# A product moved to GpSimd for two batches, an earlier TensorE warm-up, and a new order on every engine

### What is the reference?

```python
V = X @ Wv
K = exp(X @ Wk)
S = cumsum(K * V, axis=1) / (cumsum(K, axis=1) + 1e-6)   # "kv sum" over "key sum"
O = S * sigmoid(X @ Wq)
x = layernorm(X + O @ Wc)

rw = softmax(x.mean(axis=1) @ Wr + br)            # one routing per sequence
top-2 experts of 8, weights = softmax of their two rw
h = gelu(x @ W1[e] + b1[e])                        # 128 -> 512
out = sum over the two experts of w_e * (h @ W2[e] + b2[e])
x = layernorm(layernorm_gamma_beta(out + x))
```

### What was edited?

- For batches 1 and 2 the product of kv sum and inverse key sum is made by POOL (`divide_sums`), and VectorE multiplies it by the gate in one step (`attend_pooled`). The other batches keep `gate_kv` and `attend` on VectorE.
- The warm-up matmuls read a constant one that the program's preamble writes, not the tile `ones` that VectorE sets, and there are 6 of them, not 7. TensorE no longer waits for `const_ok`.
- The load of the columns of Wv and Wq is issued by SyncE, second in its queue, and no more by ScalarE.
- The lists of steps of TensorE, ScalarE, VectorE and POOL have a new order. The bridges have 7 matmuls, not 8.

```diff
-    WARM = 7
+    WARM = 6
     R = 4
+    POOL_PRODUCT = (1, 2)
...
+        one = nc.const_aps.tensor(1.0, (128, 1), F32)
...
             sp.dma_start(xt[:, 0:S], xt_d[:, 0:S]).then_inc(in_xt[0], 16)
+            sp.dma_start(wkvqc[:, D:3 * D], wkvqc_d[:, D:3 * D]).then_inc(in_vq, 16)
             sp.dma_start(xt[:, S:2 * S], xt_d[:, S:2 * S]).then_inc(in_xt[1], 16)
...
-                    pe.matmul(to, ones[:, 0:128], ones[:, 0:D], start=True, stop=True)
+                    pe.matmul(to, one.to_broadcast([128, 128]), one.to_broadcast([128, D]), start=True, stop=True)
...
+            def attend_pooled(b):
+
+                dve.wait_ge(quotient_ok, POOL_PRODUCT.index(b) + 1)
+                dve.wait_ge(q_tanh_ok, pieces(b))
+                nc.vector.scalar_tensor_tensor(out=o_t[b % R][:, :], in0=cols(q_tanh, b), scalar=1.0,
+                                               in1=kv_gate[b % R][:, :], op0=ALU.add, op1=ALU.mult).then_inc(o_t_ok, 1)
+
...
+            def divide_sums(b):
+                pool.wait_ge(kv_sum_ok, b + 1)
+                pool.wait_ge(k_inv_ok, b + 1)
+                nc.gpsimd.tensor_tensor(kv_gate[b % R][:, :], kv_sum[b % R][:, :], k_inv[b % R][:, :],
+                                        ALU.mult).then_inc(quotient_ok, 1)
```

The head of VectorE's list, from batch 1 on:

```diff
             sum_keys(1)
-            sum_kv(1)
             add_x(0)
             pair_stats(0, res1[0], 0, res1_ok, 1)
-            gate_kv(1)
             add_eps(0, 0)
             negate_mean(0, 0)
+            invert_keys(1)
             halve_br()
-            invert_keys(1)
-            attend(1)
             sum_keys(2)
+            sum_kv(1)
             sum_kv(2)
-            add_x(1)
             add_br(0)
             sort_logits(0)
             find_experts(0)
+            attend_pooled(1)
+            sum_kv(3)
+            sum_keys(3)
+            add_x(1)
```

The end of TensorE's list and of POOL's:

```diff
             up(7, 0, 0)
-            up(7, 0, 1)
             down(6, 0)
             down(6, 1)
+            up(7, 0, 1)
             up(7, 1, 0)
...
+            add_beta(7)
+            power(2, 2)
...
             power(2, 6)
             shift_mean(2, 6)
-            add_beta(7)
```

More of the change, by code:

```diff
@@ L154, in attention_free_moe_block @@
         kv_gate_ok = sem("kv_gate_ok")
+        quotient_ok = sem("quotient_ok")
         o_t_ok = sem("o_t_ok")
@@ L396, in down_last @@
                 mm.then_inc(last_out_in_ps[k][t], 1)
-            pe.wait_ge(const_ok, 1)
             keep_warm(WARM, warm_ps)
             project_first(0, 0, k_in_ps)
+            project_first(0, 2, q_in_ps)
             project_first(0, 1, v_in_ps)
-            project_first(0, 2, q_in_ps)
             project_first(1, 1, v_in_ps)
+            project_first(1, 2, q_in_ps)
             project_first(1, 0, k_in_ps)
-            project_first(1, 2, q_in_ps)
             project_v(1)
             project_k(1)
+            attn_out(0)
+            project_v(2)
+            project_k(2)
+            project_k(3)
+            bridge_attention(1, 3)
+            transpose_x1(0)
+            bridge_attention(1, 2)
+            router(0)
+            project_v(3)
             project_q(1)
-            attn_out(0)
-            project_k(2)
+            attn_out(1)
             project_q(2)
             project_q(3)
[L413 to L420, removed]
+            bridge_attention(2, 2)
+            up(0, 0, 0)
+            up(0, 1, 0)
             transpose_x1(1)
+            up(0, 0, 1)
+            router(1)
             attn_out(2)
[L423 to L426, removed]
             up(0, 1, 1)
@@ L433, in _ @@
             router(2)
+            attn_out(4)
             up(1, 0, 1)
             up(1, 1, 0)
-            attn_out(4)
             up(1, 1, 1)
@@ L439, in _ @@
             transpose_x1(3)
-            down(1, 1)
[L441 to L446, removed]
+            up(2, 0, 0)
+            router(3)
+            up(2, 1, 0)
+            transpose_x1(4)
+            attn_out(5)
+            up(2, 1, 1)
+            router(4)
+            up(2, 0, 1)
+            down(1, 1)
             down(2, 0)
-            transpose_x1(4)
+            transpose_x1(5)
             up(3, 0, 0)
[L450 to L453, removed]
             router(5)
             attn_out(6)
+            up(3, 0, 1)
+            up(3, 1, 0)
             up(3, 1, 1)
+            up(4, 0, 0)
             down(2, 1)
+            transpose_x1(6)
             down(3, 0)
+            router(6)
             attn_out(7)
-            transpose_x1(6)
-            up(4, 0, 0)
-            router(6)
+            up(4, 0, 1)
             up(4, 1, 0)
-            up(4, 1, 1)
-            up(4, 0, 1)
             down(3, 1)
@@ L470, in _ @@
             up(5, 0, 1)
+            up(4, 1, 1)
             down(4, 0)
@@ L588, in _ @@
             copy_v(0)
+            tanh_q(1)
             copy_v(1)
+            copy_v(2)
             exp_k(1)
             exp_k(2)
-            tanh_q(1)
-            copy_v(2)
+            exp_k(3)
+            norm1(0)
+            exp_k(4)
+            evacuate_x1t(0)
+            load_gelu()
+            router_tanh8(0)
+            copy_v(3)
+            copy_v(4)
             tanh_q(2)
             tanh_q(3)
[L596 to L600, removed]
             tanh_q(4)
             norm1(1)
-            copy_v(3)
-            copy_v(4)
-            router_tanh8(0)
             evacuate_x1t(1)
@@ L609, in _ @@
             gelu(0, 1, 0)
-            gelu(0, 1, 1)
             router_tanh8(1)
             router_tanh2(0)
+            gelu(0, 1, 1)
             norm1(2)
@@ L615, in _ @@
             gelu(1, 0, 0)
+            router_tanh8(2)
             gelu(1, 0, 1)
-            router_tanh8(2)
-            router_tanh2(1)
             gelu(1, 1, 0)
@@ L622, in _ @@
             evacuate_x1t(3)
+            norm1(4)
+            gelu(2, 0, 0)
+            router_tanh2(1)
+            router_tanh2(2)
+            evacuate_x1t(4)
             router_tanh8(3)
-            gelu(2, 0, 0)
-            router_tanh2(2)
             gelu(2, 0, 1)
+            norm1(5)
+            router_tanh8(4)
+            evacuate_x1t(5)
             gelu(2, 1, 0)
-            norm1(4)
             gelu(2, 1, 1)
-            evacuate_x1t(4)
-            norm1(5)
             gelu(3, 0, 0)
-            evacuate_x1t(5)
-            router_tanh8(4)
             gelu(3, 0, 1)
             norm2(0)
+            norm1(6)
+            router_tanh8(5)
             gelu(3, 1, 0)
-            norm1(6)
+            router_tanh2(3)
+            evacuate_x1t(6)
             gelu(3, 1, 1)
-            evacuate_x1t(6)
-            router_tanh2(3)
+            norm2(1)
             gelu(4, 0, 0)
-            router_tanh8(5)
-            norm2(1)
+            gelu(4, 0, 1)
             norm1(7)
             router_tanh8(6)
-            gelu(4, 0, 1)
+            evacuate_x1t(7)
+            norm2(2)
+            gelu(4, 1, 0)
+            router_tanh8(7)
             router_tanh2(4)
-            evacuate_x1t(7)
-            router_tanh2(5)
-            gelu(4, 1, 0)
             gelu(4, 1, 1)
-            norm2(2)
             gelu(5, 0, 0)
             gelu(5, 0, 1)
-            router_tanh8(7)
             norm3(0)
+            norm3(1)
             norm2(3)
-            norm3(1)
+            router_tanh2(5)
             gelu(5, 1, 0)
+            router_tanh2(6)
             gelu(5, 1, 1)
+            router_tanh2(7)
+            norm3(2)
             gelu(6, 0, 0)
+            gelu(6, 0, 1)
             norm2(4)
-            router_tanh2(6)
-            router_tanh2(7)
-            gelu(6, 0, 1)
             gelu(6, 1, 0)
-            norm3(2)
             gelu(6, 1, 1)
-            norm2(5)
             norm3(3)
             gelu(7, 0, 0)
+            norm2(5)
             norm3(4)
@@ L711, in gate_kv @@
                                                op1=ALU.mult).then_inc(kv_gate_ok, 1)
+            def attend_pooled(b):
[3 more added lines that the diff above has]
+                                               in1=kv_gate[b % R][:, :], op0=ALU.add, op1=ALU.mult).then_inc(o_t_ok, 1)
             def attend(b):
-                dve.wait_ge(kv_gate_ok, b + 1)
+                dve.wait_ge(kv_gate_ok, b + 1 - sum(p < b for p in POOL_PRODUCT))
                 dve.wait_ge(k_inv_ok, b + 1)
@@ L936, in _ @@
             find_experts(0)
+            attend_pooled(1)
+            sum_kv(3)
+            sum_keys(3)
+            add_x(1)
+            exp_denominator(0)
             pair_stats(0, res1[1], 1, res1_ok, 2)
+            negate_mean(0, 1)
             add_eps(0, 1)
-            gate_kv(2)
-            negate_mean(0, 1)
             invert_keys(2)
-            attend(2)
-            sum_keys(3)
             invert_keys(3)
-            add_x(2)
-            exp_denominator(0)
-            sum_kv(3)
+            attend_pooled(2)
@@ L948, in _ @@
+            sum_keys(4)
+            gate_kv(3)
             add_br(1)
-            pair_stats(0, res1[2], 2, res1_ok, 3)
```

(271 more changed lines are left out.)

32 lines of the change are left out of this document (2 added, 30 removed).

### What did one profiled run look like?

How to read it: one execution, slowest core, us unless ns; L and a number is a source line. 1 busy time by engine, 2 the same in 40 slices (tenths; PEclk the granted TensorE clock), 3 DMA queues, 4 the chain that set the end, 5 groups by cost and what they waited for, 6 DMA issues and landing times.

```text
span 88.9 us, 1988 instructions
## 1 busy us (share of the span) xinstructions
PE 81.2 (91%) x508; PEld 70.9 (80%) x508; DVE 71.3 (80%) x264; ACT 60.7 (68%) x162; POOL 43.2 (49%) x77
## 2 busy tenths in 40 slices
PE   4999999989999999999999999999999999997500
PEld 4976446568899899989989998899999989988400
DVE  1039999999999999999999968959366587398890
ACT  0515637977873697079793785986895978999730
POOL 0006062078234436661835807376869776957400
PEclk9999999999999999999999999999999999999997
DMA  1899940038718817757814877704878832220222
GB/s 28 226 329 152 309 110 0 0 94 224 210 23 181 289 59 138 247 159 194 309 30 119 265 203 248 243 1 133 235 223 230 259 107 59 59 63 7 59 63 59
DMA packets 12780, 13.22 MB, mean 149 GB/s; under 512 B 1248, under 2 KB 8288, under 8 KB 12768
## 3 DMA queue, kind: packets, MB, share of 16 engines
q1 hardware_dynamic: 12336, 12.82, 51.9%
q10 hardware_dynamic: 432, 0.26, 0.9%
HBM read 12.03 MB, written 1.05 MB: 147 GB/s over the span
## 4 chain that ended last, share of the span: by engine, by line
PE 74%; DVE 14%; issue 4%; POOL 2%; ACT 2%; POOLq 1%; DVEq 0%
PE bank L364 30%; PE bank L379 28%; PE bank L288 4%; PE bank L311 4%; PE bank L333 4%; PE bank L344 2%; PE bank L296 2%; DVE k_inv L698 2%; POOL rstd L1175 2%; DVE k_sum L693 2%; DVE stats L733 1%; ACT x L526 1%; PE bank L350 1%; DVE kv_sum L702 1%; DVE res L727 1%
## 5 line engine op out<-in xcount | busy, mean ns | idle before, releaser
L364 PE MATMUL bank<-x_t,w1b 128*128 128x256 f32 x128 | 31.2, 384 | 0.1
L546 ACT ACTIVATE h_t<-bank,w1b 128x256 f32<-128x256 f32 x64 | 25.9, 467 | 5.8 <-PE bank L379 3.6
L379 PEld LDWEIGHTS bank<-w,h_t 128*128 128x128 f32 x224 | 26.7, 192 | 0.5
L379 PE MATMUL bank<-w,h_t 128*128 128x128 f32 x224 | 26.9, 275 | 0.0
L364 PEld LDWEIGHTS bank<-x_t,w1b 128*128 128x128 f32 x128 | 22.8, 190 | 2.7 <-issue 0.3
L1175 POOL TENSOR_TENSOR rstd<-var_eps,neg_half 128x2 f32<-128x2 f32 x22 | 17.3, 786 | 15.5 <-DVE var_eps L744 15.2
L698 DVE RECIPROCAL k_inv<-k_sum 128x256 f32<-128x256 f32 x8 | 13.9, 1743 | 0.0
L1167 POOL TENSOR_TENSOR kv<-k_exp,v_sb 128x256 f32<-128x256 f32 x8 | 6.2, 785 | 10.1 <-ACT v_sb L514 10.1
L693 DVE TENSOR_TENSOR_SCAN k_sum<-ones,k_exp 128x256 f32<-128x256 f32 x8 | 5.4, 681 | 4.8 <-ACT k_exp L509 4.8
L526 ACT ACTIVATE x<-res,shift,rstd 128x128 f32<-128x128 f32 x16 | 7.0, 486 | 2.6 <-POOL shift L1181 2.6
L1181 POOL TENSOR_TENSOR shift<-neg_mean,rstd 128x2 f32<-128x2 f32 x21 | 4.3, 208 | 8.8 <-DVE neg_mean L749 7.3
(11 more groups left out here) (65 smaller groups left out, 114.2 us busy)
## 6 DMA issues: line engine op xcount, KB each, us to landing
w1b<-in_w1b SPq DMA_DIRECT2D x16, 258.0 KB, 3.1
w<-in_w SPq DMA_DIRECT2D x16, 256.0 KB, 3.8
b<-in_b SPq DMA_DIRECT2D x16, 64.0 KB, 3.5
x_tok<-in_x SPq DMA_DIRECT2D x1, 896.0 KB, 8.2
out<-fin SPq DMA_DIRECT2D x7, 128.0 KB, 1.8
xt<-in_xt SPq DMA_DIRECT2D x3, 256.0 KB, 4.5
xt<-in_xt SPq DMA_DIRECT2D x2, 128.0 KB, 3.1
rows<-in_rows SPq DMA_DIRECT2D x1, 132.0 KB, 5.8
```

Of the source, the lines that this page charges most:

```text
L364: mm = pe.matmul(h_ps[k][half][:, (c % 2) * S:(c % 2 + 1) * S], w1b[s][:, c * D:(c + 1) * D], x1_t[b % R][:, :], start=True, stop=True)
L379: mm = pe.matmul(out_ps[k][:, t * D:(t + 1) * D], h_t[k][:, c, t * 128:(t + 1) * 128], w2[s][:, c, :], start=(c == 0), stop=(c == NF - 1))
L546: a = nc.scalar.activation(h_t[k][:, c, :], h_ps[k][half][:, (c % 2) * S:(c % 2 + 1) * S], ACT.Gelu, bias=w1b[TOP_K * (b % R) + k][:, F + ...
```

### What were the times without the change?

| | before |
|---|---|
| time, median of 3 runs | 91.08 us (90.47 to 92.27) |
| time of the profiled execution | 90.81 us |
| its span | 88.9 us |
| TensorE (PE) busy | 81.2 us, 91% |
| VectorE (DVE) busy | 71.3 us, 80% |
| ScalarE (ACT) busy | 60.7 us, 68% |
| GpSimd (POOL) busy | 43.2 us, 49% |
| granted TensorE clock, mean | 0.994 |

### Faster or slower?

Run time went up by 1.6%.

The changed kernel takes 92.41 us (median of 10 runs, 91.88 to 93.52), the kernel before 91.0 us (10 runs on the same chip, 90.47 to 92.27). The ratio is 1.0156, with a 95% interval from 1.0124 to 1.0188: 1.4 us slower, clear of the noise, and outside the range that was given.

A forecast was written before the change was run, and what follows sets the result against it. The prediction took TensorE, running without gaps from 21 to 83 us, as the bound. Gains of 0.3 us in the head and 0.2 us in the tail, plus 0.3 us by fewer small stalls, gave 90.3 us, range 88.9 to 91.7.

The forecast's parts named there:

- the start of the first up: Head: first up near 19.8 us, not 20.89; less 0.8 us of matmuls still owed, a net gain of 0.3 us.
- The 0.3 us "by fewer small stalls": No place named: 0.3 us more gained, on top of the 0.5 us from head and tail.
- that before the last downs: TensorE before the last downs: the stall of 0.46 us stays, as up of the last quarter moves back too.
- The tail, 0.2 us to be gained: After the last matmuls: the addition of beta for batch 7, which releases the scaling, moves far forward, gaining 0.2 us.
- The other side that was named: Outputs of batches 1 and 2 some 2 us later through POOL; if norm 1 slips, TensorE stalls: 93.0 us; chance of slower 0.09.
- The warm-up as a filler: Start and bridges: the fewer warm-up and bridge matmuls only fill waits, with no gain counted.

### Why was the prediction wrong?

It forecast 90.3 us, 0.8% faster than the 91.08 us it knew, with a range of 88.9 to 91.7. Measured were 92.41 us, against 91.0 for the kernel before, 1.6% slower.

**The main cause.** The new order puts the first half of up for the second expert of batch 0 straight behind the first half for the first expert. The two loads of expert weights are issued one after the other; in the changed kernel the first was issued at 17.24 us and its up ran at 20.04 us, the second was issued at 18.36 us and landed 3.8 us later. TensorE had nothing to do from 21.17 us until 22.22 us. With that one step moved back behind the transposition, the other half and the router, the wait was gone, and the ratio of the kernel to the one before fell from 1.0156 (1.0124 to 1.0188) to 1.0073 (1.0047 to 1.01; 91.25 against 90.70 us on the same chip): about half of the loss. A like swap in the kernel before, the second expert's first half ahead of the first expert's second half, cost 1.3% (0.7 to 1.9%), but of the 0.6 us that its trace shows for the swap only 0.25 us was the wait for weights, and the rest a gelu that came late. The Trainium skill, "DMA: Bandwidth & Descriptors", section "Anatomy of one DMA — SWDGE (gpsimd) path", gives some 2.0 us fixed plus the bytes over 436 GB/s for a transfer on that path; for 258 KB an estimate from that page is 2.6 us. These loads are issued by SyncE and not by GpSimd, so the estimate is a rough one; the traces have 2.6 to 2.8 us for the first of two such loads and 3.0 to 3.8 us for the second, which is the longer one in every traced run.

**The step that failed.** The prediction took the start of the first up, expected at 19.8 us instead of 20.89, as the start of a dense stage, and subtracted only the 0.8 us of matmuls that the new order still owed: a net gain of 0.3 us. Instead the first down started 1.16 us later (25.81 against 24.65 us). The first up did start early, at 20.04 us, 0.85 us and not 1.1 us ahead. But there are two loads, and an up of the second expert can't start before the second has landed; for that wait the prediction had no term. In the kernel before that load landed just when it was wanted, as the wait of TensorE's weight loading (PEld) for it shows:

```profile
22.82 1.59 PEld L364 LDWEIGHTS bank<-x_t,w1b 128*128 128x128 f32 x8 [0.21 <-DMA w1b<-in_w1b]
```

In the changed kernel the experts were found 0.88 us earlier, and the second load landed 0.6 us earlier, at 22.18 us. Its up was asked for at 21.17 us, where the kernel before came to it at about 22.76 us (the half before it, started at 21.89 us, takes 0.87 us): 1.6 us earlier. A step moved by 1.6 us whose load moved by 0.6 us is nearly all of the 1.05 us for which TensorE stood.

**The 0.3 us "by fewer small stalls"** had no row behind it, and went the other way: from the first down to the last matmul it took 59.22 us, not 58.79. One stall did shrink, that before the last downs, from 0.46 to 0.24 us, where it was expected to stay. With the up and the tail put right, the kernel still took 1.0062 of the time before. The reason that the trace shows: the negated mean of batch 3 stood behind six longer VectorE steps, POOL waited 1.23 us for it, norm 1 of batch 3 came late and TensorE stood before its transposition. With the mean moved forward, that stall was gone, first down to last matmul took 58.65 us instead of 59.09, and the kernel took 90.76 us, 1.002 (0.9975 to 1.0066) of the kernel before. The stall and its end are shown by the traces; the 0.4 us of this one step is not certain in the timings, whose intervals overlap (1.0038 to 1.0085 without the move). The second loss is thus a wait through VectorE's queue, by the place of one small step in it.

**The tail, 0.2 us to be gained.** That the addition of beta for batch 7 released the scaling of the first half was right, and moving it did take it out of the way. But the new VectorE order put that scaling ahead of the last combine; the combine started at 85.53 us, 0.50 us after the last matmul. In the kernel before it was 0.11 us after it:

```profile
83.55 0.35 DVE L846 SCALAR_TENSOR_TENSOR y<-bank,w_top,y 128x128 f32<-128x128 f32 x1
```

The tail grew from 5.46 to 5.97 us. With the old order of VectorE's last steps the combine started after 0.10 us again, and 0.2 us of the tail came back in the trace; in the timings it is 0.1 us, within the interval. The prediction read POOL's list and not VectorE's for the tail.

**The other side that was named**, 93.0 us by products that come some 2 us later through POOL: the direction and nearly the time occurred, but not the cause. The output of batch 1 did start 2.0 us later (17.24 against 15.21 us) and its norm 1 1.25 us later (20.20 against 18.95), yet TensorE had other work in that time, 4.88 of the 5 us from 15 to 20 us. With both products back on VectorE that output still started at 17.40 us, so it is the order and not POOL that made it late; the wait for weights stayed at 0.8 us and the ratio was 1.0103 (1.0043 to 1.0164). That the POOL product costs a few tenths is neither shown nor excluded.

**The warm-up as a filler**, expected to be worth nothing: put alone on the kernel before it measured 0.9959 (0.9917 to 1.0), which fits that, or a gain of up to 0.8%.

So the loss is made of steps that are each free to move: one TensorE step, one VectorE step and the order of the tail. With those three put right the kernel is level with the one before, at 1.002 (0.9975 to 1.0066). It has in it the earlier warm-up and load, which alone measured 0.9959, so the rest of the new order may still cost a few tenths of a microsecond; that is not resolved. Why its earlier head brings no gain is open too.

### What carries over to other kernels?

Where TensorE feeds on several loads, list when each lands and what each step needs; an earlier start is worth only as much as the next load allows, and steps that hang on no load belong in the gap. When an order is changed wholesale, look in the trace before for waits that are short or zero but end on a transfer or a small step: those have no slack, and a step that is moved ahead of its transfer only waits for it (here 1.05 us). Small steps that release another engine (a mean of 0.15 us) go first in an in-order queue, the long ones behind them.

### What was not expected of the hardware?

Two loads of 258 KB issued 1.1 us apart do not land 1.1 us apart. In the changed kernel the first landed 2.8 us after its issue and the second 3.8 us after its own, so 2.1 us lay between them; in the other traces it was 1.5 to some 2.0 us. The second load also varies more from one execution to the next, 3.0 to 3.8 us against 2.6 to 2.8 us for the first. In the two traced runs with the later up that differ only in the tail, the up of the second expert started at 22.05 and 22.29 us, and no longer waited.
